# Two cross-attention layers on one core: key, value and output-projection steps and the order of ScalarE's copies moved within each batch

## The chip, the cores and the metric

The kernel runs on one core of one Trainium2 chip. The metric is the device time of one launch in microseconds (us). Three runs of the kernel before are shown, and a profile of one of them.

## What is computed

Sixteen batches, each with 100 rows of `x` (512 wide) and a context of 361 rows, go through two attention layers in a row. Everything is float32.

```python
# layer 0: 32 query heads of 16, 8 key/value heads; then residual and layer norm
q = x @ Wq + bq; k = ctx @ Wk + bk; v = ctx @ Wv + bv
attn = softmax(q k^T * 16**-0.5 + mask0)          # per head, 100 x 361
x = layernorm(attn @ v @ Wo + bo + x) * gamma + beta
# layer 1: 16 heads of 32, keys and values from the layer-normed context
a = layernorm(ctx) * ln_gamma + ln_beta
Q = x @ Wq1.T; K = a @ Wk1.T; V = a @ Wv1.T
x = x + tanh(gate) * (softmax(mask(Q K^T * 32**-0.5)) @ V @ Wo1.T)
```

## The kernel before

All orders are written out by hand: each engine has its own instruction list, and semaphores tie them. A batch has 48 heads, 32 of layer 0 and 16 of layer 1, taken as 24 pairs p = 0 to 23. Pairs 0 to 15 are layer 0 and pairs 16 to 23 are layer 1. In this document a pair's steps are called by short names:

- **score** k: TensorE (PE) computes the 100x361 scores of head k into one of three PSUM banks (`SCO`, L402 for layer 0 and L406 for layer 1). Head k may start when the shift of head k-3 is done.
- **shift** k: VectorE (DVE) adds the mask, finds the row extreme and writes `PR` (L820). Then **exp** k: ScalarE (ACT) takes the exponential and its sum (L1051).
- **TP(p)**: PE transposes the six blocks of a pair into `TP` (L416). It waits for both exps of the pair and for the copy of pair p-1 out of `TP`. `TP` has one buffer, so transposes and copies alternate.
- **copy(p)**: `TP` goes to `PT`. ACT copies pairs with p % 4 != 1 in layer 0 and the even ones in layer 1 (L1062). DVE copies the others (L831). DVE issues its copy of pair p-3 ahead of the shifts of pair p.

PE is the engine with the most work, and other matrix work is strewn between a pair's score and its TP, each in **steps** of one matmul:

- **K steps** (`keys1`, 48 a batch): the layer 1 keys of the *next* batch, 4 blocks m of 12 steps in two alternating PSUM banks `PJ`. After each block DVE scales it (`keys1_scaled`, `K1F`, L813), ACT rounds it (`keys1_high`, L1082), POOL takes the rest, and the queue of SyncE (SP) stores it to DRAM and loads it back in another layout. Block 2 may only start when block 0 is scaled.
- **V steps** (`values1`, 36 a batch): the layer 1 values, in `PJ` too. The first V step waits until block 2 of the keys is scaled.
- **O steps** (`out1`, 8 a batch, recorded as 16 matmuls of 256 columns): the last projection of the *previous* batch (L468), at pairs 6 to 8. It waits for `OT`, which DVE writes (`unit_outputs`, L853) after ACT has copied the transposed sums (`unit_sums`, L1067). `result` (L860) then makes the output, and SP stores it and loads the next `x_cols` (`XT`, in `Y`), but only behind the stores and loads of keys block 2 and 3 in its queue.
- Between pairs 15 and 16 stand layer 0's output projection (`out0`), the next batch's layer 0 keys and values, the transposes of the normed rows `Y` (L670, which wait for DVE's two halves of L989), the layer 1 queries (L684) and their replication (L700). `K1_CHAIN` is the number of K steps that are issued there; `K1_EARLY` spreads more over pairs 16 to 23, and `K1_LATE` the rest over pair 0 of the next batch.

Of the kernel before, what the change touches and what calls it, by code (L numbers as in the profile page):

```python
# [21 lines left out]
def two_layer_cross_attention(nc, x_rows, x_cols, ctx_rows, ctx_cols, mask0, mask1,  # L22
# [4 lines left out]
    C = D // P  # L27
# [19 lines left out]
    with ExitStack() as ctx:  # L47
# [104 lines left out]
        v1_mm, v1_ev = sem("v1_mm"), sem("v1_ev")  # L152
# [16 lines left out]
        def spans(counts):  # L169
            ends = {}  # L170
            at = 0
            for k in sorted(counts):
                ends[k] = (at, at + counts[k])
                at += counts[k]
            return ends

        K1_CHAIN = 2 * 3 * C - 10
        K1_EARLY = spans({16: 4, 17: 5, 18: 4, 19: 4, 20: 4, 21: 4, 22: 3, 23: 4})
        K1_EARLY = {p: (i + K1_CHAIN, j + K1_CHAIN) for p, (i, j) in K1_EARLY.items()}
        K1_AHEAD = K1_EARLY[23][1]  # L180
        K1_LATE = spans({0: 2})
        K1_STEPS = {p: (i + K1_AHEAD, j + K1_AHEAD) for p, (i, j) in K1_LATE.items()}
        V1_STEPS = spans({1: 3, 2: 3, 4: 3, 5: 3, 10: 4, 11: 4, 12: 2, 13: 5, 14: 5, 15: 4})
        FIRST_K1_STEPS = spans({2: 7, 3: 7, 4: 7, 5: 7, 6: 7, 7: 7, 8: 6})
        FIRST_V1_STEPS = spans({9: 6, 10: 6, 11: 6, 12: 6, 13: 6, 14: 4, 15: 2})
        OUT1_STEPS = {6: (0, 3), 7: (3, 6), 8: (6, 8)}
        PV0_PARTS = {9: (0, 0, 3), 12: (1, 0, 3)}
        PV1_TAIL = {3: (5, 0, 6)}

# [165 lines left out]
        def _(pe):  # L355
# [123 lines left out]
            def keys1(q, i):  # L479
                m, c, term = i // (3 * C), i // 3 % C, i % 3  # L480
                cols = slice(m * P, (m + 1) * P)
                last = mm3_step(term, PJ[:, K1_BANK[m], 0:SW], WK1h[:, c, cols], WK1l[:, c, cols], TH[:, c, :],
                                TL[:, c, :], c == 0, c == C - 1)
                if i % (3 * C) == 3 * C - 1:
                    last.then_inc(k1_mm, 1)
# [91 lines left out]
            def batch(b, first, more):  # L577
# [78 lines left out]
                if more:  # L656
                    pe.wait_ge(ct_h2, b + 2)
                    pe.wait_ge(ct_l, b + 2)
                    keys0(range(6, 12))
                    pe.wait_ge(q0_l, 4 * b + 8)  # L660
                    values0()
                    pe.wait_ge(v1_ev, 3 * b + 3)
                    for i in range(2):
                        keys1(b + 1, i)
                else:
                    repeated_keys(18)
                for c in range(C):
# [3 lines left out]
                    if c % 2 == 1:  # L671
                        last.then_inc(yt_mm, 1)
                if more:
                    for i in range(2, 4):
                        keys1(b + 1, i)
                    pe.wait_ge(k0_l, b + 2)
                else:
                    repeated_keys(3)
# [6 lines left out]
                                         start=c == 0, stop=c == C - 1)  # L685
                last.then_inc(q1_mm, 1)
                if more:
                    for i in range(4, 10):
                        keys1(b + 1, i)
                    values0_transposed(b + 1)  # L690
                    rstd_rows(b + 1)
                else:
                    repeated_keys(6)
# [7 lines left out]
                                         start=hl == 0, stop=hl == 1)  # L701
                    last.then_inc(rep_mm, 1)
                if more:
                    for i in range(10, K1_CHAIN):
                        if i == 3 * C:
                            pe.wait_ge(v0_ev, b + 2)
                        keys1(b + 1, i)
                else:
                    repeated_keys(6)

                for p in range(L0P, NPAIR):
                    if p == 16:
                        pe.wait_ge(rep_act, 2 * b + 1)
                        pe.wait_ge(k1ld[0], 64 * b + 64)
                    elif p == 17:
                        pe.wait_ge(rep_act, 2 * b + 2)
                    elif p == 20:
                        pe.wait_ge(k1ld[1], 64 * b + 64)
                    if p > 17:
                        pe.wait_ge(shifted, NH * b + 2 * p - 2)  # L720
                    score(b, 2 * p)
                    if more and p in K1_EARLY:
                        for i in range(*K1_EARLY[p]):
                            if i == 6 * C:
                                pe.wait_ge(k1_f, 4 * b + 5)
                            elif i == 9 * C:
                                pe.wait_ge(k1_f, 4 * b + 6)
                            keys1(b + 1, i)
                    elif not more:
                        repeated_keys(3)  # L730
                    if p > 16:
                        pe.wait_ge(shifted, NH * b + 2 * p - 1)
                    if p == 16:
                        pe.wait_ge(rep_dve, 2 * b + 1)
                    elif p == 17:
                        pe.wait_ge(rep_dve, 2 * b + 2)
                    score(b, 2 * p + 1)
                    if p == 23:
                        if more:
                            pe.wait_ge(rs_ev, b + 2)  # L740
                        if first:
                            pe.wait_ge(gb_ev, 1)
                    if first and p == 20:
                        pe.wait_ge(vb_ev, 1)
                        pe.wait_ge(rs_ev, 2)
                        for c in range(C):
                            last = pe.matmul(OA[:, :], VBC[:, c:c + 1].to_broadcast([P, P]), WO1[:, c, :], start=c == 0,
                                             stop=c == C - 1)
                        last.then_inc(gb_mm, 1)
                    if p >= 18:  # L750
                        transpose_probs(b, p - 2)
# [271 lines left out]
        def _(act):  # L1023
# [25 lines left out]
            def exps(b, k):  # L1049
                act.wait_ge(shifted, NH * b + k + 1)  # L1050
                act.activation(PR[0:T, k % NPR, 0:S], PR[0:T, k % NPR, 0:S], ACT.Exp, bias=MN[0:T, k:k + 1],  # L1051
                               scale=-1.0, accum_out=SM[0:T, k:k + 1]).then_inc(prob, 1)
# [68 lines left out]
            def batch(b, first, more):  # L1121
                for p in range(L0P + 1):
                    if p > 0:
                        exps(b, 2 * p - 2)
                        if p == 5:
                            probs_out(b, 2)
                        exps(b, 2 * p - 1)
                    elif not first:
                        exps(b - 1, NH - 2)
                        exps(b - 1, NH - 1)  # L1130
                    if p >= 3 and p != 5 and (p - 3) % 4 != 1:
                        probs_out(b, p - 3)
                    elif p == 1 and not first:
                        probs_out(b - 1, NPAIR - 2)
                    if p == 5 and not first:
                        unit_sums(b - 1, 2, C * T)
                    if p == 13:
                        unit_sums(b, 0, 2 * T)
                    if first and p == 1:
                        act.wait_ge(kb_mm, 2)  # L1140
                        act.activation(VBC[:, :], TP[:, 0, 0:C], ACT.Copy).then_inc(vb_ev, 1)
                    elif first and p == 3:
                        act.wait_ge(wv_c, C)
                        act.activation(flat(WV1h), PT_flat[:, WV1_AT:WV1_AT + C * D], ACT.Copy).then_inc(v1w_h, 1)
                    elif first and p in (5, 7, 9, 11):
                        keys1_high(b, (p - 5) // 2, first)
                    elif not first and p == 2:
                        keys1_high(b, 2, first)
                    elif not first and p == 8:
                        keys1_high(b, 3, first)  # L1150
                    if p == 12:
                        if more:
                            act.wait_ge(c_st, 3 * b + 6)
                        values1(b, 0, PJ[0:SP, 0, :])
                    elif p == 14:
                        values1(b, 1, PJ[0:SP, 1, :])
# [24 lines left out]
                if more:  # L1181
                    rstd_out(b + 1)
                for p in range(L0P + 1, NPAIR):
                    if p in (19, 21, 23):
                        probs_out(b, p - 3)
                    exps(b, 2 * p - 2)
                    exps(b, 2 * p - 1)
                    if more and p == 18:
                        keys1_high(b + 1, 0, False)
                    elif more and p == 21:  # L1190
                        keys1_high(b + 1, 1, False)
                    if first and p == 21:
                        act.wait_ge(gb_mm, 1)
                        act.activation(GB[:, :], OA[:, :], ACT.Copy, scale=GT[:, 0:1]).then_inc(gb_ev, 1)
# [126 lines left out]
```

## Time and profile before

| what | value |
|---|---|
| median of 3 runs | 1181.17 us (1179.43 to 1181.47) |
| time of the profiled execution | 1181.17 us |
| span in its trace (first to last instruction) | 1179.4 us |
| PE busy | 1122.6 us, 95% |
| DVE busy | 761.8 us, 65% |
| ACT busy | 780.7 us, 66% |
| POOL busy | 247.5 us, 21% |
| granted TensorE clock, mean | 0.991 of 2.4 GHz |
| one batch, score 0 to score 0 (476.88 to 545.75) | 68.87 us |

The profile is one execution. Busy shares overlap, and PE's matmuls are pipelined, so their recorded durations overlap too. For PE the distance between two starts is what counts. The batch most looked at is the one whose layer 1 pairs run from 532 to 546 us and the next one's layer 0 pairs from 545.75 us on.

### The profile page before, as it was taken

The numbers are of one execution on the slowest core, as the hardware profiler recorded it, in microseconds if no ns is written. First come the engines' busy times: TensorE is split into PE (matmuls) and PEld (weight loads), VectorE is DVE, ScalarE is ACT, GpSimd is POOL, SyncE is SP. The second block draws the span as 40 slices with busy tenths as digits, with TensorE's granted clock in tenths as the row PEclk, the third lists the DMA queues.
The fourth block names the chain that finished last, engine by engine and source line by source line (L and its number), as shares of the span: only waits on it lengthen the run. The fifth ranks groups of instructions, "written<-read, shape, count | busy, mean of one in ns | idle before, by whom it ended". The sixth has DMA issues, their size and how long they took to land.

```text
span 1179.4 us, 27836 instructions
## 1 busy us (share of the span) xinstructions
PE 1122.6 (95%) x10003; PEld 935.4 (79%) x10003; DVE 761.8 (65%) x2370; ACT 780.7 (66%) x2179; POOL 247.5 (21%) x264
## 2 busy tenths in 40 slices
PE   3989999999999999999999999999999999999997
PEld 3678788787877878787887878788787878878786
DVE  4355676767577675747767675766757477675735
ACT  3374766848486684848668484866848487684844
POOL 2041212122131212213121221312122131212210
PEclk9799999999999999999999999999999999999999
DMA  7666546646464564547457454745745474574330
GB/s 238 163 186 126 144 104 135 163 94 171 104 164 107 124 162 105 147 116 164 118 118 171 103 152 109 159 119 117 174 105 144 115 167 108 123 174 99 97 66 8
DMA packets 78073, 155.19 MB, mean 132 GB/s; under 512 B 10528, under 2 KB 47200, under 8 KB 77296
## 3 DMA queue, kind: packets, MB, share of 16 engines
q1 hardware_dynamic: 77936, 153.40, 53.6%
q8 instruction: 81, 1.33, 0.5%
q14 instruction: 56, 0.46, 0.1%
HBM read 113.72 MB, written 39.65 MB: 130 GB/s over the span
## 4 chain that ended last, share of the span: by engine, by line
PE 77%; DVE 7%; DMA 6%; ACT 5%; issue 3%; SPq 1%; POOL 1%; DVEq 0%; POOLq 0%; ACTq 0%
PE PJ L365 20%; PE TP L416 15%; PE OA L436 5%; PE SCO L684 5%; PE SCO L402 5%; PE SCO L460 5%; PE PJ L378 5%; PE PJ L468 4%; PE OA L441 3%; ACT PR L1051 3%; DVE PR L820 3%; PE SCO L365 3%; PE SCO L406 3%; DMA Y<-x_cols 2%; DVE PT L831 1%
## 5 line engine op out<-in xcount | busy, mean ns | idle before, releaser
L1051 ACT ACTIVATE PR<-PR,MN 100x361 f32<-100x361 f32 x768 | 450.2, 589 | 83.3 <-DVE MN L820 79.1
L820 DVE CUSTOM_DVE_ANT_0 PR<-SCO,MK 100x361 f32<-100x361 f32 x768 | 382.9, 530 | 137.0 <-PE SCO L402 101.7
L416 PEld LDWEIGHTS TP<-ident,PR 100*128 100x128 f32 x2304 | 222.6, 141 | 86.1 <-issue 58.9
L416 PE MATMUL TP<-ident,PR 100*128 100x100 f32 x2304 | 266.1, 251 | 13.5 <-ACT PT L1062 4.8
L1062 ACT ACTIVATE PT<-TP 121x600 f32<-121x600 f32 x256 | 169.3, 661 | 47.0 <-PE TP L416 46.9
L1051 ACT ACTIVATION_READ_ACCUMULATOR PR<-PR,MN 100x1 f32 x768 | 145.3, 189 | 0.0
L402 PE MATMUL SCO<-K0S,Q0S 128*100 128x362 f32 x512 | 142.4, 359 | 2.4 <-DMA K0S<-k_scr 1.6
L831 DVE COPY PT<-TP 121x600 f32<-121x600 f32 x128 | 100.0, 781 | 37.6 <-PE TP L416 36.9
L1222 POOL TENSOR_TENSOR K1F<-K1F,KB 128x364 f32<-128x364 f32 x64 | 50.8, 793 | 257.9 <-DVE K1F L813 257.9
L1225 POOL TENSOR_TENSOR K1HL<-K1F,K1HL 128x364 fp32r<-128x364 f32 x64 | 61.9, 967 | 195.4 <-ACT K1HL L1082 195.4
L365 PE MATMUL PJ<-TH,WK1h 128*128 128x364 f32 x256 | 86.2, 337 | 3.0 <-DVE K1F L813 3.0
L365 PE MATMUL PJ<-TH,WK1l 128*128 128x364 f32 x256 | 86.8, 339 | 0.0
L365 PE MATMUL PJ<-TL,WK1h 128*128 128x364 f32 x256 | 85.2, 333 | 0.0
L406 PE MATMUL SCO<-K1S,Q1S 128*100 128x362 f32 x256 | 83.5, 346 | 0.0
L365 PE MATMUL PJ<-WV1h,TH 128*121 128x512 f32 x192 | 78.4, 408 | 5.1 <-DVE K1F L813 5.1
L1253 POOL TENSOR_TENSOR R<-R,ROWS 100x512 f32<-100x512 f32 x16 | 21.7, 1356 | 264.9 <-DMA R<-x_rows 264.9
L365 PE MATMUL PJ<-WV1l,TH 128*121 128x512 f32 x192 | 76.9, 400 | 0.0
L365 PE MATMUL PJ<-WV1h,TL 128*121 128x512 f32 x192 | 75.8, 395 | 0.0
L436 PE MATMUL OA<-PT,V0P 121*32 121x200 f32 x1536 | 74.9, 336 | 0.0
L468 PE MATMUL PJ<-WO,OT 128*100 128x256 f32 x256 | 64.0, 384 | 9.1 <-DVE OT L853 9.1
L402 PEld LDWEIGHTS SCO<-K0S,Q0S 128*100 128x100 f32 x512 | 65.5, 168 | 6.3 <-issue 5.2
L378 PE MATMUL PJ<-Y,WQ 128*128 128x100 f32 x512 | 65.0, 276 | 1.6 <-DMA Y<-x_cols 1.6
(140 smaller groups left out, 1808.6 us busy)
## 6 DMA issues: line engine op xcount, KB each, us to landing
K1S<-k_scr SPq DMA_DIRECT2D x128, 364.0 KB, 6.3
k_scr<-K1HL SPq DMA_DIRECT2D x64, 364.0 KB, 3.1
Q0S<-q_scr SPq DMA_DIRECT2D x128, 100.0 KB, 3.9
K0S<-k_scr SPq DMA_DIRECT2D x64, 182.0 KB, 5.0
AT<-ctx_cols SPq DMA_DIRECT2D x16, 722.0 KB, 11.0
V<-ctx_rows SPq DMA_DIRECT2D x16, 484.0 KB
q_scr<-QHL SPq DMA_DIRECT2D x16, 400.0 KB, 2.5
k_scr<-K1HL SPq DMA_DIRECT2D x32, 182.0 KB, 3.0
```

Of the source, the lines that this page charges most:

```text
L365: return pe.matmul(dst, w, x, start=start and term == 0, stop=stop and term == 2)
L378: last = pe.matmul(PJ[:, 1, g * T:(g + 1) * T], WQ0[:, c, g * P:(g + 1) * P], XT[:, c, :], start=c == 0, stop=c == C - 1)
L402: pe.matmul(dst, Q0S[:, G, j, 2 * gh + gl, :], K0S[:, j, 0:SE], start=True, stop=True).then_inc(scored, 1)
L406: pe.matmul(dst, Q1S[:, j, m, :], K1S[:, j, m, 0:SE], start=True, stop=True).then_inc(scored, 1)
L416: last = pe.transpose(TP[:, k % 2, c * T:(c + 1) * T], PR[0:T, k % NPR, c * SP:c * SP + P], ident[0:T, 0:T])
L436: last = pe.matmul(OA[32 * j:32 * j + 32, 0:2 * T], lhs, rhs, start=gh == 0 and c == 0, stop=gh == 1 and c == SC - 1)
L468: last = pe.matmul(PJ[0:T, 1, cols], OT[:, c, :], WO1[:, c, cols], start=c == 0, stop=c == C - 1)
L820: dve.tensor_tensor_reduce(out=PR[0:T, k % NPR, 0:S], in0=SCO[0:T, k % 3, 0:S], in1=mask[0:T, :], scale=scale, scalar=3.4e38, op0=ALU.add, ...
L831: dve.tensor_copy(PT[0:SP, h % 2, 2 * (p % 4):2 * (p % 4) + 2, :], TP[0:SP, :, 0:SC * T]).then_inc(pt_dve, 1)
L1051: act.activation(PR[0:T, k % NPR, 0:S], PR[0:T, k % NPR, 0:S], ACT.Exp, bias=MN[0:T, k:k + 1], scale=-1.0, accum_out=SM[0:T, k:k + 1]).the ...
L1062: act.activation(PT[0:SP, h % 2, 2 * (p % 4):2 * (p % 4) + 2, :], TP[0:SP, :, 0:SC * T], ACT.Copy).then_inc(pt_act, 1)
L1225: pool.tensor_tensor(K1HL[:, m % 2, 1, :], K1F[:, :], K1HL[:, m % 2, 0, :].bitcast(F32), ALU.subtract).then_inc(k1_l, 1)
```

## The change

It moves work and adds none; the number of instructions of each kind stays the same.

- K steps: the two ahead of the `Y` transposes go. `K1_CHAIN` is 12 and not 14 (2 after the transposes, 6 after the queries, 4 after the replication), pairs 16 to 23 keep their counts with indices two lower, and pair 0 of the next batch takes 4 and not 2. Two waits move with them.
- V steps: pairs 4 and 5 have 2 each and not 3, and pair 8 gets 2.
- O steps: pairs 6 and 7 have 4 each. Before they were 3, 3 and 2 at pairs 6, 7, 8.
- ACT, layer 0, pair 5: exp 8, exp 9, copy(2). Before, copy(2) stood between the two exps.
- ACT: `keys1_high` of block 3 at pair 5, before at pair 8.
- ACT, layer 1, pairs 19, 21 and 23: the first exp of the step stands ahead of the copy (copy(16), copy(18), copy(20)). Before, the copy came first.

```diff
-        K1_CHAIN = 2 * 3 * C - 10
+        K1_CHAIN = 2 * 3 * C - 12
-        K1_LATE = spans({0: 2})
+        K1_LATE = spans({0: 4})
-        V1_STEPS = spans({1: 3, 2: 3, 4: 3, 5: 3, 10: 4, 11: 4, 12: 2, 13: 5, 14: 5, 15: 4})
+        V1_STEPS = spans({1: 3, 2: 3, 4: 2, 5: 2, 8: 2, 10: 4, 11: 4, 12: 2, 13: 5, 14: 5, 15: 4})
-        OUT1_STEPS = {6: (0, 3), 7: (3, 6), 8: (6, 8)}
+        OUT1_STEPS = {6: (0, 4), 7: (4, 8)}
...
-                    pe.wait_ge(v1_ev, 3 * b + 3)
-                    for i in range(2):
-                        keys1(b + 1, i)
...
-                    for i in range(2, 4):
+                    pe.wait_ge(v1_ev, 3 * b + 3)
+                    for i in range(2):
                         keys1(b + 1, i)
...
-                    for i in range(4, 10):
+                    for i in range(2, 8):
                         keys1(b + 1, i)
...
-                    for i in range(10, K1_CHAIN):
-                        if i == 3 * C:
-                            pe.wait_ge(v0_ev, b + 2)
+                    for i in range(8, K1_CHAIN):
                         keys1(b + 1, i)
...
                         for i in range(*K1_EARLY[p]):
-                            if i == 6 * C:
+                            if i == 3 * C:
+                                pe.wait_ge(v0_ev, b + 2)
+                            elif i == 6 * C:
                                 pe.wait_ge(k1_f, 4 * b + 5)
...
                         exps(b, 2 * p - 2)
-                        if p == 5:
-                            probs_out(b, 2)
                         exps(b, 2 * p - 1)
...
-                    if p >= 3 and p != 5 and (p - 3) % 4 != 1:
+                    if p >= 3 and (p - 3) % 4 != 1:
                         probs_out(b, p - 3)
...
-                    elif not first and p == 8:
+                    elif not first and p == 5:
                         keys1_high(b, 3, first)
...
                 for p in range(L0P + 1, NPAIR):
+                    exps(b, 2 * p - 2)
                     if p in (19, 21, 23):
                         probs_out(b, p - 3)
-                    exps(b, 2 * p - 2)
                     exps(b, 2 * p - 1)
```

## Rows read from the trace of the kernel before

**Rows 1.** The page's TensorE clock in 40 slices, in tenths of full speed.

```profile
PEclk9799999999999999999999999999999999999999
```

**Rows 2.** Waits of PE over the span: total us, times, longest us.

```profile
PE PJ L365 <- DVE K1F L813: 8.1, 30, 0.3
PE PJ L378 <- DMA Y<-x_cols: 1.6, 3, 0.7
```

**Rows 3.** Timeline around the `Y` transposes: start us, duration, engine, line, operation.

```profile
523.91 0.88 DVE L989 SCALAR_TENSOR_TENSOR Y<-Y,YRS,ROWS 100x256 f32<-100x256 f32 x2
524.48 0.33 PE L365 MATMUL PJ<-TH,WK1l 128*128 128x364 f32 x1
524.65 0.59 PE L670 MATMUL SCO<-ident,Y 100*128 100x100 f32 x4
525.01 0.41 PE L365 MATMUL PJ<-TL,WK1h 128*128 128x364 f32 x1
```

**Rows 4.** PE's timeline, layer 1: K steps, TP(16), TP(17), TP(18), score 0.

```profile
534.54 0.32 PE L365 MATMUL PJ<-TL,WK1h 128*128 128x364 f32 x1
535.07 0.43 PE L365 MATMUL PJ<-TH,WK1h 128*128 128x364 f32 x1 [0.20 <-DVE K1F L813]
...
535.83 0.68 PE L416 MATMUL TP<-ident,PR 100*128 100x100 f32 x6
...
537.37 0.71 PE L416 MATMUL TP<-ident,PR 100*128 100x100 f32 x6
...
539.08 0.71 PE L416 MATMUL TP<-ident,PR 100*128 100x100 f32 x6
...
545.75 0.57 PE L402 MATMUL SCO<-K0S,Q0S 128*100 128x362 f32 x2
```

**Rows 5.** ACT's timeline, layer 1: `keys1_high` block 0, copy(16), copy(18).

```profile
536.09 0.49 ACT L1082 ACTIVATE K1HL<-K1F 128x364 fp32r<-128x364 f32 x1
536.55 0.67 ACT L1062 ACTIVATE PT<-TP 121x600 f32<-121x600 f32 x1
...
539.83 0.67 ACT L1062 ACTIVATE PT<-TP 121x600 f32<-121x600 f32 x1 [0.29 <-PE TP L416]
```

**Rows 6.** DVE's timeline, layer 1: copy(17).

```profile
538.16 0.78 DVE L831 COPY PT<-TP 121x600 f32<-121x600 f32 x1
```

**Rows 7.** PE's timeline, layer 0: a V step, TP(1), V step, TP(3), O steps, TP(5), TP(7).

```profile
547.85 0.49 PE L365 MATMUL PJ<-WV1h,TH 128*121 128x512 f32 x1 [0.35 <-DVE K1F L813]
...
552.87 0.70 PE L416 MATMUL TP<-ident,PR 100*128 100x100 f32 x6
...
556.11 0.39 PE L365 MATMUL PJ<-WV1l,TH 128*121 128x512 f32 x1
556.34 0.71 PE L416 MATMUL TP<-ident,PR 100*128 100x100 f32 x6
...
557.90 1.54 PE L468 MATMUL PJ<-WO,OT 128*100 128x256 f32 x6 [0.52 <-DVE OT L853]
...
561.42 0.68 PE L416 MATMUL TP<-ident,PR 100*128 100x100 f32 x6
...
565.37 0.71 PE L416 MATMUL TP<-ident,PR 100*128 100x100 f32 x6
```

**Rows 8.** ACT's timeline, layer 0: exp 8, `unit_sums`, exp 16, copy(6).

```profile
554.88 0.60 ACT L1051 ACTIVATE PR<-PR,MN 100x361 f32<-100x361 f32 x1 [0.99 <-DVE MN L820]
...
556.67 0.49 ACT L1067 ACTIVATE SX<-PJ 128x400 f32<-128x400 f32 x1
...
563.41 0.60 ACT L1051 ACTIVATE PR<-PR,MN 100x361 f32<-100x361 f32 x1 [0.85 <-DVE MN L820]
...
564.58 0.65 ACT L1062 ACTIVATE PT<-TP 121x600 f32<-121x600 f32 x1
```

**Rows 9.** DVE's timeline, layer 0: copy(5), shift 16.

```profile
562.14 0.78 DVE L831 COPY PT<-TP 121x600 f32<-121x600 f32 x1 [0.83 <-PE TP L416]
562.84 0.53 DVE L820 CUSTOM_DVE_ANT_0 PR<-SCO,MK 100x361 f32<-100x361 f32 x1
```

## The prediction, made before the changed kernel was run

> **What bounds the kernel now.** The page first: PE is busy 95% of the span, DVE and ACT two thirds. So PE's own work is the floor, and a change that only moves work can gain what PE waits and lose what it is made to wait. I then read PE's waits [rows 2], and the timelines of PE, ACT and DVE side by side over one batch, from 524 to 566 us [rows 3 to 9]. The reader is to see two things. First, the visible waits are few: 30 on `K1F` (two a batch, 8.1 us in all), one a batch on `OT`, three on `x_cols`. Second, in two stretches PE runs in lockstep with a chain through the other engines, because `TP` has one buffer: TP, copy, next TP. From copy(16) at 536.55 on ACT to TP(17) at 537.37 are 0.82 us, and from copy(17) at 538.16 on DVE to TP(18) at 539.08 are 0.92 us [rows 4 to 6]. PE has just about enough between two TPs to cover that, so the chain has no slack there, and ACT being 66% busy says nothing about it.
>
> Prices by PE starts, not by the idle column: one K step is 0.17 us (524.48 to 524.65) [rows 3], one V step 0.23 (556.11 to 556.34), one matmul of the O steps 0.22: six last 1.54, one of them 0.4, which leaves five distances in 1.1 to 1.15 [rows 7]. The wait on `K1F` shows the difference: a K step starts at 534.54, the next at 535.07, so 0.53 - 0.17 = 0.36 us are lost, while the idle column says 0.20 [rows 4]. The Trainium skill (Perfetto Trace Analysis, section Tensor Engine Instruction) says that the end of a TensorE instruction in a profile is an estimate of the profiler, while starts are recorded; by the idle column the most that this stall could give back would be 0.20 a batch, by starts 0.36.
>
> **The change part by part.** Times are those of the batch shown; later parts move with the earlier ones.
>
> *Two K steps leave the place ahead of the `Y` transposes.* DVE's second half of `Y` is ready at 523.91 + 0.88 = 524.79, and the four transposes end with the next K step at 525.01 [rows 3]. The third transpose needs that half, so it can't start before about 524.85 with or without the two steps. The next K step starts at 525.01 again, only it is step 0 and not step 2. What was covered is now a stall of 2 x 0.17 = 0.33 us, and the steps are owed: 0 in time so far, 0.33 in work.
>
> *`K1F` of block 0.* With indices two lower, step 24, the first that must wait for block 0 to be scaled, stands two steps later in PE's list. PE fills the wait with two steps that it did before, and of the 0.36 us only 0.03 are left. TP(16) comes 0.33 us earlier, at about 535.50. The gain: 0.33.
>
> *ACT, pairs 19, 21, 23.* Here I expect the gain to be lost. At 536.09 ACT does `keys1_high`, at 536.55 copy(16) [rows 5]. Both hang on ACT's own queue, not on PE, so an earlier TP(16) moves neither. Now exp 36 comes first; its shift is long done, so it runs at 536.55 and copy(16) starts one exp later. Two exps in a row take 564.58 - 563.41 = 1.17 us [rows 8], one 0.58. TP(17) goes from 537.37 to 537.95, though PE was ready earlier than before. Behind it DVE's copy(17) follows, less some 0.05 us that DVE had to spare. At pair 21 exp 40 waits for shift 40, which DVE does after copy(17). Call the start of copy(17) S. The copy holds DVE 0.70 us (562.14 to 562.84), exp starts 0.57 after shift (562.84 to 563.41) [rows 8, 9] and takes 0.58, so copy(18) can start at S + 1.85. Before it started at 539.83 = S + 1.67 [rows 5, 6]. That costs 0.18, and the same again at pair 23. Sum: 0.58 + 2 x 0.18 - 2 x 0.05 = 0.84 us. Score 0 of the next batch goes from 545.75 to 546.59. Bounds: if PE's slack swallowed all of it, 0 and the gain of 0.33 stands; at most 3 x 0.58 = 1.74. I take 0.84, as each link has a row.
>
> *Two more K steps at pair 0.* They pay the debt. The first V step at 547.85 waits for `K1F`, idle 0.35 [rows 7], by starts about 0.49; the 0.33 us of K steps lie in that wait, and the V step, 2.10 us after score 0 by DVE's chain, moves by the 0.84 only. If DVE were not late, they would cost 0.33. Late next: TP(23), behind copy(22), which moves by 0.84 too. So from one layer 0 to the next, +0.84 us.
>
> *Pairs 4 to 8.* The O steps at 557.90 wait for `OT`. Its chain is DVE's copy(1) after TP(1) at 552.87, shift 8, exp 8 at 554.88, then exp 9, copy(2) and `unit_sums` at 556.67 in some order [rows 7, 8]. ACT is busy from 554.88 to there with the same three instructions, so the new order moves `unit_sums` by less than 0.1 us and the O steps still start near 557.90. But two V steps, 0.46 us, no longer stand ahead of them. TP(3) is late as well, as copy(2) comes after exp 9: 554.88 + 1.17 = 556.05, + 0.82 = 556.87 and not 556.34. That alone is hidden, because PE would wait for `OT` anyway.
> Then eight matmuls of O steps and not six stand ahead of TP(4), and eight ahead of TP(5): four more than before, so TP(5) goes from 561.42 to 561.42 + 4 x 0.22 = 562.29. Behind TP(5) runs a chain that PE can't shorten: copy(5) on DVE 0.72 later (562.14), shift 16 0.70 later, exp 16 0.57, two exps 1.17, copy(6) at 564.58, TP(7) at 565.37, in all 3.95 us [rows 7 to 9]. Before, PE filled this with four matmuls of O steps (0.87) at pair 8, and now with two V steps (0.46); the rest, 0.4, is a stall at TP(6) and TP(7). TP(7) comes at 562.29 + 3.95 = 566.24, 0.87 later, with the same work behind it. The row of `unit_sums` leaves 0.06 that the new order may save: 0.81 to 0.87, I take 0.84. Bounds: 0 if all chains had slack, and 0.46 + 0.53 = 1.0 if TP(3)'s delay added to it.
>
> *`keys1_high` of block 3 at pair 5* takes ACT 0.46 between `unit_sums` and exp 10; copy(3) moves by that, but TP(4) now stands behind two more O matmuls, which hide it. In SP's queue the store and load of blocks 2 and 3 come some 4 us earlier, and so does the load of `x_cols` behind them. That should end PE's three waits of 1.6 us [rows 2]: -1.6. The other moves of waits cost nothing: `v0_ev` and `v1_ev` are long there.
>
> **Sum.** Layer 1: 16 batches x 0.84 = 13.4. Layer 0: 15 batches (the first has its own lists) x 0.84 = 12.6. Less 1.6: +24.4 us on the profiled execution's 1181.17, which is also the median of the runs shown. That gives 1205.6; I say 1205.
>
> **Rivals.**
> - *Faster.* ACT and DVE have slack that one batch does not show me, both reorderings and the O steps are free, and what stays is the `K1F` stall filled. Price: 15 x 0.33 + 1.6 = 6.6, so 1174.6. For it: a third of ACT's time is idle, 0.85 and 0.99 us of it right here [rows 8]. Against it: these idles stand ahead of the chain, not within it. It decides if copy(16) is not followed at once by TP(17). Chance 0.12.
> - *Only layer 0 costs.* The swap at pairs 19 to 23 is free: 15 x (0.84 - 0.33) - 1.6 = +6, so 1187. Against it: 536.55 + 0.82 = 537.37 [rows 4, 5]. Chance 0.10.
> - *Only layer 1 costs.* V and O steps as placed now cover as well as before: 13.4 - 1.6, so 1193. Chance 0.14.
> - *No measurable change*, costs and gains cancel: 0.05.
> - *The clock falls.* The new stalls add some 2 us of idleness a batch to PE. The trace grants full speed in all slices but the first two [rows 1], through waits of 0.5 us. Were a tenth of the clock lost in each batch, as in a slice of the beginning, 69 us x 0.1 x 15 would give about 1300. The Trainium skill (TensorE: Matmul & The Clock Gate, Part 1 and Part 4) says that the gate grants half speed after idleness, and that transposes do not count as activity in the same way; in this trace the transposes of every pair stand among other matmuls, and no slice after the second shows less than full speed. Chance 0.02.
> - The forecast: 0.57, with its own range of 1196 to 1213.
>
> **How the numbers follow.** About 0.2% (2.4 us) is what a measurement can tell from no change. Slower: 0.57 + 0.10 + 0.14 + 0.02 = 0.83. Same 0.05, faster 0.12. The range of 8 in 10 leaves out the faster case, no change and the clock, 0.19 in all. It reaches down to the layer 0 case at 1187 less 0.2 us a batch (15 x 0.2 = 3), 1184, and up by 0.2 us for each of the two costs (16 x 0.4 = 6.4), 1212.
>
> **What the changed profile would show.** Period of a batch about 70.5 us instead of 68.87. Right: the wait on `K1F` at pair 18 nearly gone and at pair 1 shorter; TP(16) to TP(17) about 2.4 us and not 1.54; ACT starting TP's copies one exp later; score 0 at +0.8; O steps 5.0 us after TP(1) as now, TP(5) to TP(7) still 3.95 with a wait ahead of TP(6); no wait on `x_cols`. Wrong: if TP(16) to TP(17) stays under 1.7, if O steps move forward against TP(1) by 0.4 us, or if the V step at pair 1 gets later against score 0.

## The result and the profile after

The changed kernel took 1202.11 us (median of 4 runs, 1200.76 to 1204.41), the kernel before in the same comparison 1181.18 us (1179.43 to 1181.47). The ratio is 1.0182, with a 95% interval from 1.0163 to 1.0202: 20.9 us slower. 1205 had been forecast, in a range of 1184 to 1212. The profiled execution of the changed kernel has a span of 1203.0 us, against 1179.4.

First the waits of PE over the span (total us, times, longest us), which answer to [rows 2]. Line numbers from L662 on are up to four lower than in the kernel before.

```profile
PE TP L416 <- ACT PT L1060: 28.0, 39, 2.7
...
PE TP L416 <- DVE PT L829: 3.0, 17, 0.3
PE SCO L667 <- DVE Y L987: 1.3, 4, 0.3
PE PJ L468 <- DVE OT L851: 1.3, 1, 1.3
```

Two rows of the same list of the kernel before:

```profile
PE PJ L468 <- DVE OT L853: 9.1, 16, 1.3
PE TP L416 <- ACT PT L1062: 4.8, 5, 3.3
```

No wait on `K1F` and none on `x_cols` is left, and of 16 on `OT` only the last batch's. A reader who took only these for the bill would expect a faster kernel. But one line has grown: TP waits for ACT's copy 39 times, 28.0 us, and before 5 times, 4.8 us. Two waits a batch are new in it, 0.68 us ahead of TP(17) and 0.80 ahead of TP(3). The second is in part the old wait on `OT` under another name: the O steps stand right behind TP(3), and they start 4.98 us after TP(1), before 5.03.

A batch now takes 70.32 us from score 32 to score 32 (541.82 to 612.14), and not 68.88 (532.22 to 601.10): 1.44 us more. Most batches agree within 0.02 us. The next four views show where the 1.44 us are. PE's timeline in layer 1, which answers to [rows 4]:

```profile
541.82 0.32 PE L406 MATMUL SCO<-K1S,Q1S 128*100 128x362 f32 x1
...
544.46 0.32 PE L365 MATMUL PJ<-TL,WK1h 128*128 128x364 f32 x1
544.66 0.43 PE L365 MATMUL PJ<-TH,WK1h 128*128 128x364 f32 x1
...
545.10 0.68 PE L416 MATMUL TP<-ident,PR 100*128 100x100 f32 x6
...
547.46 0.71 PE L416 MATMUL TP<-ident,PR 100*128 100x100 f32 x6 [0.69 <-ACT PT L1060]
...
556.07 0.57 PE L402 MATMUL SCO<-K0S,Q0S 128*100 128x362 f32 x2
556.48 0.33 PE L365 MATMUL PJ<-TL,WK1h 128*128 128x364 f32 x1
...
558.17 0.49 PE L365 MATMUL PJ<-WV1h,TH 128*121 128x512 f32 x1
...
612.14 0.33 PE L406 MATMUL SCO<-K1S,Q1S 128*100 128x362 f32 x1
```

The first row is score 32, the first of layer 1, from which I count, and the last is the next batch's. In the kernel before the two started at 532.22 and 601.10:

```profile
532.22 0.33 PE L406 MATMUL SCO<-K1S,Q1S 128*100 128x362 f32 x1
...
601.10 0.33 PE L406 MATMUL SCO<-K1S,Q1S 128*100 128x362 f32 x1
```

From score 32 on, TP(16) came after 3.61 us and comes now after 3.28, because step 24 no longer waits (0.20 us between two starts, a step being 0.17). TP(17) came after 5.15 us and comes now after 5.64, score 0 of the next batch after 13.53 and now after 14.25. So TP(16) is 0.33 us earlier, TP(17) 0.49 later and score 0 0.72 later. The first V step follows score 0 by 2.10 us as before, with two more K steps in between. ACT's timeline shows why, and answers to [rows 5]: `keys1_high`, exp 36, copy(16).

```profile
545.68 0.49 ACT L1080 ACTIVATE K1HL<-K1F 128x364 fp32r<-128x364 f32 x1
546.08 0.59 ACT L1049 ACTIVATE PR<-PR,MN 100x361 f32<-100x361 f32 x1
...
546.66 0.65 ACT L1060 ACTIVATE PT<-TP 121x600 f32<-121x600 f32 x1
...
549.47 0.60 ACT L1049 ACTIVATE PR<-PR,MN 100x361 f32<-100x361 f32 x1 [0.41 <-DVE MN L818]
...
550.07 0.65 ACT L1060 ACTIVATE PT<-TP 121x600 f32<-121x600 f32 x1
```

PE in layer 0, which answers to [rows 7]: TP(1), TP(3), O steps, TP(5), TP(6), TP(7).

```profile
563.20 0.71 PE L416 MATMUL TP<-ident,PR 100*128 100x100 f32 x6
...
567.19 0.71 PE L416 MATMUL TP<-ident,PR 100*128 100x100 f32 x6 [0.79 <-ACT PT L1060]
...
568.18 1.97 PE L468 MATMUL PJ<-WO,OT 128*100 128x256 f32 x8
...
572.55 0.68 PE L416 MATMUL TP<-ident,PR 100*128 100x100 f32 x6
...
574.20 0.70 PE L416 MATMUL TP<-ident,PR 100*128 100x100 f32 x6 [0.16 <-DVE PT L829]
...
576.51 0.71 PE L416 MATMUL TP<-ident,PR 100*128 100x100 f32 x6
```

After TP(1) come TP(3) at 3.99 us (before 3.47), the O steps at 4.98 (5.03), TP(5) at 9.35 (8.55) and TP(7) at 13.31 (12.50). The last interval, TP(5) to TP(7), is 3.96 us and was 3.95. The rows of DVE and ACT that fill it, copy(5), shift 16 and exp 16, answer to [rows 8, 9] and stand at the same distances:

```profile
573.27 0.78 DVE L829 COPY PT<-TP 121x600 f32<-121x600 f32 x1 [1.26 <-PE TP L416]
573.97 0.53 DVE L818 CUSTOM_DVE_ANT_0 PR<-SCO,MK 100x361 f32<-100x361 f32 x1
```

```profile
574.54 0.60 ACT L1049 ACTIVATE PR<-PR,MN 100x361 f32<-100x361 f32 x1 [1.67 <-DVE MN L818]
```

Layer 1 gives +0.72 us a batch and TP(1) to TP(7) +0.81. The stretches between give 0.09 back: score 0 to TP(1) takes 7.13 us (before 7.12), and TP(7) to the next score 32 takes 35.63 us (before 35.73).

### The profile page after: what moved, and what is told of

Read it like the earlier page. It is cut to its first block, busy times and chain, and to the rows that moved or that the text cites. A ratio compares the mean times of both kernels' runs of the same rounds, so it can differ in the third digit from the quotient of the medians.

```text
span 1203.0 us, 27836 instructions
## 1 busy us (share of the span) xinstructions
PE 1137.0 (95%) x10003; PEld 936.4 (78%) x10003; DVE 765.7 (64%) x2370; ACT 783.2 (65%) x2179; POOL 250.5 (21%) x264
## 4 chain that ended last, share of the span: by engine, by line
PE 81%; ACT 7%; DVE 6%; issue 4%; DMA 1%; POOL 1%; SPq 0%; DVEq 0%; ACTq 0%; POOLq 0%
PE PJ L365 19%; PE TP L416 18%; PE OA L436 6%; PE SCO L402 6%; PE PJ L468 5%; PE SCO L460 5%; PE SCO L682 5%; PE PJ L378 4%; ACT PR L1049 3%; PE OA L441 3%; DVE PT L829 2%; PE SCO L365 2%; DVE PR L818 2%; ACT PT L1060 2%; PE SCO L406 2%
## 5 line engine op out<-in xcount | busy, mean ns | idle before, releaser
L818 DVE DVE_READ_ACCUMULATOR2_ANT MN<- 100x1 f32 x768 | 64.1, 83 | 0.0
```

Of the source, the lines that this page charges most:

```text
L818: dve.tensor_tensor_reduce(out=PR[0:T, k % NPR, 0:S], in0=SCO[0:T, k % 3, 0:S], in1=mask[0:T, :], scale=scale, scalar=3.4e38, op0=ALU.add, ...
```

## The experiments

The kernel before was run beside each: 1181.33 us for the first four runs, 1181.08 us for the others (both medians).

### The changed kernel without the swap in layer 1

```diff
                 for p in range(L0P + 1, NPAIR):
-                    exps(b, 2 * p - 2)
                     if p in (19, 21, 23):
                         probs_out(b, p - 3)
+                    exps(b, 2 * p - 2)
                     exps(b, 2 * p - 1)
```

> The changed kernel, with copy(16), copy(18) and copy(20) back ahead of the first exp of pairs 19, 21 and 23. Theory (the chain of exp, copy and TP sets layer 1): TP(17) follows copy(16) by 0.82 us again, and score 0 comes 0.72 us earlier in each of 16 batches, 11.5 us: about 1190.5 us. As the chain pins TP(17) to ACT's queue, the K1F stall that the later K indices fill gives nothing beyond that. Rival one (ACT has slack, the moved K steps are what costs in layer 1): about 1202, no change. Rival two (the K1F stall filled is a gain of 0.33 us a batch once the swap is gone, as the prediction's bound had it): 1202 - 11.5 - 5 = 1185.6 us.

Measured: 1189.97 us, ratio to before 1.0066 (1.0051 to 1.0081). The median is 12.1 us below the changed kernel's, near the theory's 11.5, and both rivals fall. Layer 1 of this run on PE, score 32, TP(16), TP(17) and score 0:

```profile
536.49 0.33 PE L406 MATMUL SCO<-K1S,Q1S 128*100 128x362 f32 x1
...
539.78 0.68 PE L416 MATMUL TP<-ident,PR 100*128 100x100 f32 x6
...
541.56 0.71 PE L416 MATMUL TP<-ident,PR 100*128 100x100 f32 x6
...
549.87 0.57 PE L402 MATMUL SCO<-K0S,Q0S 128*100 128x362 f32 x2
```

TP(16) is 3.29 us behind score 32, early as in the changed kernel. TP(17) is at 5.07 us, 0.08 earlier than before, and score 0 at 13.38, 0.15 earlier. So filling the `K1F` wait brings 0.15 us a batch at score 0 and not 0.33: the copy chain keeps the rest. Against this run the swap costs 14.25 - 13.38 = 0.87 us in that stretch, and 0.94 us a batch (70.32 against 69.38), more than the theory's 0.72: it also takes away the 0.15 that the moved K steps bring. The spans of the two profiled executions, 1203.0 and 1188.3 us, lie 14.7 apart and fit that better than the medians do.

### The changed kernel without the V and O moves

```diff
-        V1_STEPS = spans({1: 3, 2: 3, 4: 2, 5: 2, 8: 2, 10: 4, 11: 4, 12: 2, 13: 5, 14: 5, 15: 4})
+        V1_STEPS = spans({1: 3, 2: 3, 4: 3, 5: 3, 10: 4, 11: 4, 12: 2, 13: 5, 14: 5, 15: 4})
-        OUT1_STEPS = {6: (0, 4), 7: (4, 8)}
+        OUT1_STEPS = {6: (0, 3), 7: (3, 6), 8: (6, 8)}
```

> The changed kernel, with the V steps (3 and 3 at pairs 4 and 5) and the O steps (3, 3, 2) where they were before; the order of copy(2) and keys1_high at pair 5 stays changed. Theory: 0.81 us a batch go, 15 batches, 12.2 us: about 1190 us, with TP(3) still late at about 4.0 us after TP(1), and the O steps still 5.0 us after TP(1). Rival (copy(2) behind exp 9 and keys1_high at pair 5 are what costs in layer 0): 1198 to 1202 us.

Measured: 1190.85 us, ratio 1.0078 (1.0063 to 1.0093). TP(1), TP(3), O steps, TP(5) and TP(7) in this run:

```profile
556.54 0.71 PE L416 MATMUL TP<-ident,PR 100*128 100x100 f32 x6
...
560.52 0.71 PE L416 MATMUL TP<-ident,PR 100*128 100x100 f32 x6 [0.32 <-ACT PT L1060]
...
561.50 1.54 PE L468 MATMUL PJ<-WO,OT 128*100 128x256 f32 x6
...
565.18 0.68 PE L416 MATMUL TP<-ident,PR 100*128 100x100 f32 x6
...
569.14 0.71 PE L416 MATMUL TP<-ident,PR 100*128 100x100 f32 x6
```

TP(3) is still late (3.98 us after TP(1)), the O steps are where they were (4.96), and TP(7) is at 12.60, 0.10 behind the kernel before. The late copy(2) and `keys1_high` at pair 5 together cost these 0.1 us; they were not tried apart. The V and O steps are the rest of the cost of layer 0.

### O steps alone, on the kernel before

```diff
-        OUT1_STEPS = {6: (0, 3), 7: (3, 6), 8: (6, 8)}
+        OUT1_STEPS = {6: (0, 4), 7: (4, 8)}
```

> The kernel before, with the O steps as 4 and 4 at pairs 6 and 7 alone. Theory (the 3.95 us from TP(5) to TP(7) are a chain that nothing shortens): TP(5) moves by 0.87 us and TP(7) with it, though the work is the same: 15 x 0.87 = 13 us, about 1194 us. Rival (PE's work is what counts, and only V steps taken from ahead of the OT wait cost): 1181 us, no change.

Measured: 1193.48 us, ratio 1.0103 (1.0086 to 1.012), 12.2 us above the kernel before, where the theory had 13 and the rival 0. This is the run that separates work from order: PE does the same steps between TP(1) and TP(7). TP(1), O steps, TP(5), TP(6), TP(7):

```profile
556.95 0.71 PE L416 MATMUL TP<-ident,PR 100*128 100x100 f32 x6
...
561.98 1.97 PE L468 MATMUL PJ<-WO,OT 128*100 128x256 f32 x8 [0.52 <-DVE OT L853]
...
566.36 0.68 PE L416 MATMUL TP<-ident,PR 100*128 100x100 f32 x6
...
568.01 0.70 PE L416 MATMUL TP<-ident,PR 100*128 100x100 f32 x6 [0.64 <-DVE PT L831]
...
570.32 0.70 PE L416 MATMUL TP<-ident,PR 100*128 100x100 f32 x6
```

TP(5) is at 9.41 us (+0.86), and TP(5) to TP(7) takes 3.96 us though PE has 0.87 us less to do in it. In its place stands the wait ahead of TP(6), 0.64 by the idle column.

### V steps alone, on the kernel before

```diff
-        V1_STEPS = spans({1: 3, 2: 3, 4: 3, 5: 3, 10: 4, 11: 4, 12: 2, 13: 5, 14: 5, 15: 4})
+        V1_STEPS = spans({1: 3, 2: 3, 4: 2, 5: 2, 8: 2, 10: 4, 11: 4, 12: 2, 13: 5, 14: 5, 15: 4})
```

> The kernel before, with the V steps as 2 and 2 at pairs 4 and 5 and 2 at pair 8 alone. Theory: the wait on OT grows by 0.46 us, TP(5) stays 8.55 us after TP(1), and pair 8 holds 0.46 us more work where PE had no slack: 15 x 0.46 = 7 us, about 1188 us. If the two halves of this change added up, O alone and V alone would be 0.81 us a batch together; the theory has 0.87 and 0.46, as each moves the other's stall. Rival (V steps are free to move as PE waits for OT anyway): 1181 us.

Measured: 1185.04 us, ratio 1.0031 (1.0014 to 1.0047): a cost, but of 3.7 us and not 7. TP(5) and TP(7) of this run, TP(1) being at 556.19:

```profile
564.67 0.68 PE L416 MATMUL TP<-ident,PR 100*128 100x100 f32 x6
...
568.95 0.74 PE L416 MATMUL TP<-ident,PR 100*128 100x100 f32 x6
```

TP(5) is at 8.48 us, 0.07 early, and TP(5) to TP(7) takes 4.28 us, 0.33 more and not 0.46. So PE had about 0.13 us to spare in that interval, which I had taken as none, and the sum is +0.26 us a batch (15 x 0.26 = 3.9). O alone and V alone add to 12.2 + 3.7 = 15.9 us; together they cost 1202.11 - 1190.85 = 11.3. They do not add, because two V steps at pair 8 lie within the hole that the O steps leave there: the wait ahead of TP(6) is 0.64 us with the O steps alone and 0.16 in the changed kernel, and two V steps are 0.46.

### The swap alone, on the kernel before

```diff
                 for p in range(L0P + 1, NPAIR):
+                    exps(b, 2 * p - 2)
                     if p in (19, 21, 23):
                         probs_out(b, p - 3)
-                    exps(b, 2 * p - 2)
                     exps(b, 2 * p - 1)
```

> The kernel before, with the first exp ahead of copy(16), copy(18) and copy(20) at pairs 19, 21 and 23, and nothing else. Theory: TP(17) hangs on ACT's queue whatever the K steps do, so the cost is the same 0.72 us a batch as within the whole change: 16 x 0.72 = 11.5, about 1193 us. Rival (part of the layer 1 cost comes from the K steps that were moved, which fill the stalls elsewhere): 1185 to 1188 us.

Measured: 1192.35 us, ratio 1.0098 (1.0084 to 1.0111): 11.3 us for the theory's 11.5. Without any moved K step score 0 comes 14.25 us after score 32, as in the changed kernel, so the rival falls. The K steps have one part only: they bring 0.15 us a batch, and the swap takes it.

### The moved K steps, copy(2) and keys1_high alone

The edit is that of the first two runs together, on the changed kernel; `keys1_high` of block 3 stays at pair 5, and copy(2) behind exp 9.

> The changed kernel with both undone, the swap at pairs 19 to 23 and the V and O steps: what is left is the moved K steps, copy(2) behind exp 9 and keys1_high of block 3 at pair 5. Theory: the K steps lose 0.33 us ahead of the Y transposes and give it back at the two K1F stalls, the chain pins the rest; layer 0 costs 0.1 us a batch more (as in the run without the V and O moves); the waits on x_cols go. 1181 + 1.5 - 2 = about 1180.5 us, between 1178.5 and 1182.5. Rival (the costs add up otherwise, the K moves give 0.33 us a batch): 1176 us. Rival (they cost 0.33 us a batch): 1186 us.

Measured: 1178.62 us, ratio 0.9977 (0.9966 to 0.9987). What is left of the change is slightly faster than the kernel before, by 2.5 us. Both rivals, 5 us down and 5 up, fall. Score 0 comes 0.14 us earlier in layer 1 (13.39 us after score 32), and TP(7) to the next score 32 takes 35.61 us, 0.12 less; against this stand 0.1 us in layer 0. That is a batch of 68.7 us for 68.88. The waits on `x_cols` are gone too (1.6 us of idle in [rows 2]). How the 2.5 us divide among these was not tried.

### Other K counts, on the kernel before

The experiments say where time can be had: ahead of copy(16), where ACT's queue holds PE, and not at the visible waits.

```diff
-        K1_EARLY = spans({16: 4, 17: 5, 18: 4, 19: 4, 20: 4, 21: 4, 22: 3, 23: 4})
+        K1_EARLY = spans({16: 2, 17: 4, 18: 4, 19: 4, 20: 4, 21: 4, 22: 5, 23: 4})
-        K1_LATE = spans({0: 2})
+        K1_LATE = spans({0: 3})
```

> The kernel before, with the K steps of pairs 16 to 23 as 2, 4, 4, 4, 4, 4, 5, 4 (were 4, 5, 4, 4, 4, 4, 3, 4) and 3 at pair 0 (were 2). Theory: fewer steps ahead of TP(16) let shifts 33 and 35 and K1F of block 0 come 0.35 us earlier, so keys1_high, copy(16) and TP(17) do too; the two steps put at pair 22 lie in the 0.36 us that PE waits there for copy(19), and the one at pair 0 in the wait on K1F: 15 x 0.35 = 5 us less, about 1176 us. Rival (the chain is bound elsewhere, or the steps cost where they are put): 1181 us or more.

Measured: 1173.36 us, ratio 0.9938 (0.9925 to 0.9951), 7.7 us faster, more than the 5 expected. TP(17) comes 4.74 us after score 32 (531.25 to 535.99, before 5.15) and score 0 13.05 us after it (at 544.30, before 13.53): 0.48 a batch at score 0, where I had expected 0.35.

### The same, and keys1_high behind copy(16)

```diff
-                    elif not first and p == 8:
+                    elif not first and p == 6:
                         keys1_high(b, 3, first)
...
+                    if more and p == 19:
+                        keys1_high(b + 1, 0, False)
                     exps(b, 2 * p - 2)
                     exps(b, 2 * p - 1)
-                    if more and p == 18:
-                        keys1_high(b + 1, 0, False)
-                    elif more and p == 21:
+                    if more and p == 21:
                         keys1_high(b + 1, 1, False)
```

> The run before this one, and on ACT keys1_high of block 0 behind copy(16) instead of ahead of it, and keys1_high of block 3 at pair 6 instead of pair 8. Theory: with TP(16) early, copy(16) may follow exp 35 at once, 0.46 us earlier; TP(17) and all that follows come 0.82 us earlier than in the kernel before: 15 x 0.8 = 12 us less, and the waits on x_cols go, 2 us: about 1167 to 1170 us. Rival (only PE's work and its visible waits count, of which 0.36 and 0.49 us a batch are K1F's and already used up): no gain over the run before this one.

Measured: 1167.79 us, ratio 0.9891 (0.9875 to 0.9907): 13.3 us faster than the kernel before and 34 us faster than the changed one. On ACT, exp 35 is followed at once by copy(16), then `keys1_high`:

```profile
529.58 0.60 ACT L1051 ACTIVATE PR<-PR,MN 100x361 f32<-100x361 f32 x1
530.17 0.65 ACT L1062 ACTIVATE PT<-TP 121x600 f32<-121x600 f32 x1
530.73 0.49 ACT L1082 ACTIVATE K1HL<-K1F 128x364 fp32r<-128x364 f32 x1
```

TP(17) starts at 530.97, 0.80 us after that copy. Score 0 comes 12.68 us after score 32, 0.37 a batch less than in the run before this one, and 15 x 0.37 = 5.6 us, as much as the median fell. So an instruction taken from ahead of copy(16) is a gain, as one put there was a loss. `keys1_high` of block 3 at pair 6 was not tried alone; the two waits on `x_cols` of the run before this one, 1.5 us, are gone as well.

## Why the prediction was right, and where it was not

- **Lockstep of TP and copy in layer 1.** Right. ACT's swap set the cost, with and without the other moves (12.1 and 11.3 us). TP(16) to TP(17) takes 2.36 us; about 2.4 had been forecast, and before it was 1.54.
- **Size of the layer 1 term: 0.84 forecast, 0.72 measured.** The part that was too big is the first, 0.58 us for copy(16), which measured 0.49 at TP(17). I read 536.09 to 536.55 as ACT being busy with `keys1_high`; after it, ACT's next instruction can start 0.40 us later (545.68 to 546.08), so before copy(16) had in fact waited some 0.06 us for TP(16). "Both hang on ACT's own queue, not on PE" was nearly but not wholly so. The two later swaps behaved as worked out: exp 40 to copy(18) is 0.60 us and copy(18) starts at S + 1.87 with copy(17) at 548.20, for the forecast S + 1.85.
- **`K1F` of block 0.** The wait went as forecast (0.03 us left, TP(16) 0.33 earlier). The sentence "The gain: 0.33", which I carried into the lower bound and the prices of the rivals, was wrong: without the swap, score 0 gained 0.15 us, and the run with the moved K steps, copy(2) and `keys1_high` alone was at 1178.6 us, where the rival "faster" had 1174.6. The same argument that made the swap costly, TP(17) tied to ACT, also takes most of this gain; in these two places I had applied it to the loss only. As to its size, TP(16) came 0.33 us earlier, so the wait was worth what the starts said and more than the 0.20 of the idle column.
- **`Y` transposes.** Right in most batches. From the last step of layer 0's values to the next K step behind the transposes were 0.86 us with two K steps in them, and are 0.86 now with none. In every fourth batch DVE's `Y` comes later. Such a batch was 0.24 us longer than its neighbours (69.12 us) and is 0.37 longer now (70.69), with a wait of 0.3 us ahead of the transposes: the four waits on `Y` in the list above. The rows before and after:

```profile
524.15 0.33 PE L365 MATMUL PJ<-TL,WV0h 128*128 128x364 f32 x1
...
525.01 0.41 PE L365 MATMUL PJ<-TL,WK1h 128*128 128x364 f32 x1
```

```profile
533.87 0.32 PE L365 MATMUL PJ<-TL,WV0h 128*128 128x364 f32 x1
...
534.73 0.42 PE L365 MATMUL PJ<-TH,WK1h 128*128 128x364 f32 x1
```

- **K steps at pair 0.** Right: hidden, V step 2.10 us after score 0.
- **Layer 0: 0.84 forecast, 0.81 measured,** with each stage where it was put (us after TP(1), forecast and measured): TP(3) 4.00 and 3.99, O steps 5.03 and 4.98, TP(5) 9.42 and 9.35, then 3.95 and 3.96. The run with the O steps alone shows the mechanism. What I took for zero slack of PE between TP(5) and TP(7) was about 0.13 us, which only the run with the V steps alone made visible.
- **`x_cols`.** Its three waits went, but the reason that the prediction gave is not shown. They are gone as well in the runs with the O steps, the V steps or the swap alone, where `keys1_high` of block 3 stayed at pair 8. That the queue moved is seen: the load of the keys starts 9.9 us after TP(1) and not 14.7, and `x_cols` follows. The SP queue after:

```profile
573.12 1.75 SPq L265 DMA_DIRECT2D K1S<-k_scr  x4
575.65 0.36 SPq L326 DMA_DIRECT2D Y<-x_cols  x1
```

and before:

```profile
567.60 1.75 SPq L265 DMA_DIRECT2D K1S<-k_scr  x4
569.44 0.38 SPq L326 DMA_DIRECT2D Y<-x_cols  x1
```

- **Sum.** +24.4 forecast, +20.9 in the medians. By the batch it was 1.68, less the waits on `x_cols`, and is 1.44. Of the 0.24 between them 0.12 are layer 1, 0.03 layer 0, and 0.09 the stretches between, which the sum had at nothing: TP(7) to the next score 32 takes 35.6 us in the four runs that have the moved K steps, and 35.7 in the kernel before and in the five runs without them; which instruction gives this was not traced. Over the batches that is 1.9 + 0.5 + 1.4 = 3.8 us, about the 3.5 that are missing. The spans of the two profiled executions differ by more, 23.6 us. Of that 2.3 lie ahead of the first batch's score 32 (at 113.64 before, 115.92 after), where the granted clock was lower after: 0.67 of full speed from 30 to 60 us and 0.94 from 60 to 90, before 0.74 and 1.00.
- **The clock.** It did not fall. From 90 us on the mean granted clock is 1.00 of full speed in both profiles, so 2.4 GHz, with waits of 0.8 us in every batch. The slices after the change:

```profile
PEclk9699999999999999999999999999999999999999
```

## What to carry to other kernels

Where two engines pass one buffer to and fro, look for the chain and price each instruction that stands in its way at nearly its full time, however idle the engine is on average: one 0.58 us exponential ahead of one copy cost 0.5 us a batch. A visible wait on the busiest engine is only worth filling if no chain pins the next meeting point; check the same meeting point for the gain as for the loss. Work placed between two meeting points is cover, so moving it is free only while both intervals stay longer with it than their chain.

## What the runs showed that I had not expected

The visible waits say little about order: in the changed kernel the waits on `K1F`, 8.1 us, and almost all on `OT`, 9.1 us, were gone from their places, and it was 1.8% slower. And moves that each cost time did not add: 12.2 and 3.7 us apart, 11.3 us together. In the other direction, three K steps fewer ahead of TP(16), a copy moved ahead of one rounding, and another rounding done two pairs earlier brought 13.3 us, 1.1%, with no work taken away.
